# K and Q of the first attention: projected once a batch and spread by DMA

## The diff under test

The stacked weights stay for group 0 of the first batch only. Otherwise K and Q are projected once a batch for all 16 heads (three passes each, in group 2 of the batch before; for the first batch ahead of the first step), split into a high and a low half, written to device memory in six DMAs of 128 x 512 elements (K high twice and low once, Q high twice and low once) and fetched for each group by two DMAs into its stacks; the rows of constants are written there once. The weights of the second attention are loaded behind the first fetch. The values are projected in group 0 rather than 1, and the statistics of the next batch are taken one tile at a time in group 0. The transposes of the output go to the other set of banks, ScalarE copies them out (`keep_rows`) and GpSimd, not VectorE, divides. TensorE gets 14 products of the identity around the first transposes, and 27 more of 128 x 512 that nothing reads: three behind each of segments 0 and 2 to 7 of the first step, and behind segments 1 and 3 of the second.

```diff
-    c.wqa_hi = c.sb("wqa_hi", [P, GROUPS, P], F32R)
-    c.wka_hi = c.sb("wka_hi", [P, GROUPS, P], F32R)
+    c.w0_hi = c.sb("w0_hi", [P, 2, P], F32R)
+    c.wa_hi = c.sb("wa_hi", [P, 3, P], F32R)
...
 def set_constants(c, pool):
+    pool.memset(c.stack[:, 1, :].bitcast(F32), 1.0).then_inc(c.set_const, 1)
+    pool.memset(c.q_stack[:, 1, :].bitcast(F32), 0.0).then_inc(c.set_const, 1)
...
 def orders_a():
-    n_order, t_order = [], [("LN", 0)] + [(w, n) for n in range(2) for w in "KQ"]
+    n_order, t_order = [], [("LN", 0), ("K0", 0), ("Q0", 0), ("KF", 0), ("QF", 0)]
...
+            if i == 1:
+                n_order += [("V", b)] if own and g == 0 else []
...
             if i == 4:
-                t_order += [("K", s + 2)] if s + 2 < STEPS else []
+                t_order += [("K", b + 1)] if own and g == 2 and b + 1 < B else []
             if i == 6:
-                t_order += [("Q", s + 2)] if s + 2 < STEPS else []
+                t_order += [("Q", b + 1)] if own and g == 2 and b + 1 < B else []
...
         def _(pe):
+            def keep_clock_with_identity(count):
+                for _ in range(count):
+                    pe.matmul(ps[:, 7, 0:P], c.ident[:], c.ident[:], start=True, stop=True)
+            def keep_clock_with_weights(count):
+                for _ in range(count):
+                    pe.matmul(ps[:, 7, :], c.wa_hi[:, 0, :], c.xn_hi[:], start=True, stop=True)
+            def project_k(b):
+                pe.wait_ge(c.xn_lo_ok, b + 1)
+                three_passes(pe, t_slot("K", b), (c.wa_hi[:, 0, :], c.wa_lo[:, 0, :]), (c.xn_hi[:], c.xn_lo[:]))\
+                    .then_inc(c.t_ps, 1)
...
             def segment(s, i):
                         if i == 0 and a == 0:
-                            pe.wait_ge(c.ka_ok, s + 1)
-                            pe.wait_ge(c.qa_ok, s + 1)
+                            if s == 0:
+                                pe.wait_ge(c.k0_ok, 1)
+                                pe.wait_ge(c.q0_ok, 1)
+                            else:
+                                pe.wait_ge(c.rows_in, 2 * 16 * s)
...
             def step(s):
                 segment(s, 0)
                 if s >= 3:
                     turn_output(s - 3)
-                if g == 1:
-                    project_values(b)
                 if g == 3 and b > 0:
-                    output_product(b - 1)
+                    turn_batch(b - 1)
+                if s == 0:
+                    keep_clock_with_weights(3)
...
                 segment(s, 1)
+                if g == 0:
+                    project_values(b)
+                if s == 1:
+                    keep_clock_with_weights(3)
...
                 segment(s, 4)
-                if s + 2 < STEPS:
-                    project_k(s + 2)
-                if g == 2 and b > 0:
-                    turn_batch(b - 1)
+                if g == 2 and b + 1 < B:
+                    project_k(b + 1)
+                if g == 3 and b > 0:
+                    output_product(b - 1)
+                if s == 0:
+                    keep_clock_with_weights(3)
...
             pe.wait_ge(c.ident_loaded, 16)
+            keep_clock_with_identity(10)
             turn_input(0)
+            keep_clock_with_identity(4)
             pe.wait_ge(c.w_lo, 1)
-            project_k(0)
+            project_first(0, "K0")
+            project_first(1, "Q0")
             pe.wait_ge(c.w_lo, 2)
-            project_q(0)
-            project_k(1)
-            project_q(1)
+            project_half(0, "KF", c.kf_ps)
+            project_half(1, "QF", c.qf_ps)
...
         def _(dve):
             def step(s):
                     maxima(s, i)
-                    if i == 0 and s >= 3:
-                        divide(s - 3)
-                    if i == 0 and g == 1:
+                    if s == 0 and i == 0:
+                        first_low(1, c.qa_hi, c.qa_lo)
+                    if i == 1 and g == 0:
                         keep_values(b)
+                    if i % 2 and g == 0 and b + 1 < B:
+                        if s == 0 and i == 1:
+                            dve.wait_ge(c.x_loaded, (B - 1) * 16)
+                        ln_one(c, dve, 0, b + 1, i // 2)
+                    if i == 0 and g == 1 and b + 1 < B:
+                        ln_all(c, dve, 0, b + 1)
-                    if i == 2 and g == 1 and b + 1 < B:
-                        ln_statistics(c, dve, 0, b + 1)
...
         def _(act):
+            def keep_rows(g):
+                act.wait_ge(c.t_ps, t_done("O", g))
+                if g > 0:
+                    act.wait_ge(c.oa_div, g)
+                act.activation(c.o_tok[:], ps[:, t_bank(("O", g)), :].rearrange("p (t j d) -> p t j d", t=TILES, j=GROUP)
+                               [:, :, :, 0:HD_A + 1], ACT.Copy).then_inc(c.t_free, 1)
             def step(s):
                 exponentials(s, 0)
+                if s >= 3:
+                    keep_rows(s - 3)
...
-                if s + 2 < STEPS:
-                    keep_k(s + 2)
+                if g == 2 and b + 1 < B:
+                    keep_k(b + 1)
...
         def _(sp):
+            def send_rows(b):
+                sp.wait_ge(c.ka_hi, b + 1)
+                sp.dma_start(rows_of(0, 0), half(0, 0).bitcast(F32)).then_inc(c.rows_out, 16)
+                sp.dma_start(rows_of(0, 2), half(0, 0).bitcast(F32)).then_inc(c.rows_out, 16)
...
+                sp.wait_ge(c.rows_out, 6 * 16 * (b + 1))
+            def fetch_rows(n):
+                g = n % GROUPS
+                if n >= 4:
+                    sp.wait_ge(c.t_ps, t_done("T", SEGS * (n - 3) - 1, 1))
+                sp.dma_start(k_stack(n).bitcast(F32), d["rows"][0][GROUP * g:GROUP * (g + 1)].rearrange("h r n -> (h r) n"))\
+                    .then_inc(c.rows_in, 16)
+                if n >= 3:
+                    sp.wait_ge(c.t_ps, t_done("M", n - 3))
+                sp.dma_start(q_stack(n).bitcast(F32), d["rows"][1][GROUP * g:GROUP * (g + 1)].rearrange("h r n -> (h r) n"))\
+                    .then_inc(c.rows_in, 16)
+                sp.wait_ge(c.rows_in, 2 * 16 * n)
             first_loads_sync(c, sp, d)
-            later_loads(c, sp, d)
...
+            for n in range(STEPS):
+                if n % GROUPS == 0:
+                    send_rows(n // GROUPS)
+                if n > 0:
+                    fetch_rows(n)
+                if n == 1:
+                    later_loads(c, sp, d)
...
         def _(pool):
-            def stack_k(n):
...
-            def stack_q(n):
...
+            def split_k(b):
+                pool.wait_ge(c.t_free, t_done("K", b))
+                if b > 0:
+                    pool.wait_ge(c.rows_out, 6 * 16 * b)
+                pool.tensor_copy(half(0, 0), c.pre[:, 0, :]).then_inc(c.ka_hi, 1)
+                pool.wait_ge(c.ka_hi, b + 1)
+                pool.tensor_tensor(half(0, 1), c.pre[:, 0, :], half(0, 0).bitcast(F32), ALU.subtract).then_inc(c.ka_lo, 1)
+            def divide(g):
...
+                pool.tensor_tensor(c.inv_a[:], c.o_tok[:, :, :, HD_A],
+                                   c.minus_one[:].rearrange("p (t j) -> p t j", t=1).broadcast_to([P, TILES, GROUP]),
+                                   ALU.pow).then_inc(c.oa_inv, 1)
+                pool.wait_ge(c.oa_inv, g + 1)
+                pool.tensor_tensor(c.a_tok[:, :, at:at + BLK].rearrange("p t (j d) -> p t j d", j=GROUP),
+                                   c.o_tok[:, :, :, 0:HD_A],
+                                   c.inv_a[:].rearrange("p t (j a) -> p t j a", a=1)
+                                   .broadcast_to([P, TILES, GROUP, HD_A]), ALU.mult).then_inc(c.oa_div, 1)
...
             def step(s):
                 if s >= 1:
                     split_maxima(s - 1)
+                if s >= 3:
+                    divide(s - 3)
...
-                if s + 2 < STEPS:
-                    stack_k(s + 2)
+                if g == 2 and b + 1 < B:
+                    split_k(b + 1)
...
+    d["rows"] = [nc.dram_tensor("rows_" + w, (HEADS, BLK, S), F32, kind="Internal").ap() for w in "kq"]
```

More of the change, by code:

```diff
@@ L164, in semaphores @@
         "xn_hi_ok", "xn_lo_ok", "x_bias")
[L166 to L169, removed]
+    c.n_ps, c.n_free, c.t_ps, c.t_free, c.oa_ps, c.oa_sb, c.oa_inv, c.oa_div = c.sems(
+        "n_ps", "n_free", "t_ps", "t_free", "oa_ps", "oa_sb", "oa_inv", "oa_div")
+    c.k0_low, c.k0_ok, c.q0_low, c.q0_ok = c.sems("k0_low", "k0_ok", "q0_low", "q0_ok")
+    c.kf_ps, c.qf_ps = c.sems("kf_ps", "qf_ps")
+    c.ka_hi, c.ka_lo, c.qa_hi, c.qa_lo, c.m_hi, c.m_lo = c.sems(
+        "ka_hi", "ka_lo", "qa_hi", "qa_lo", "m_hi", "m_lo")
+    c.rows_set, c.rows_out, c.rows_in = c.sems("rows_set", "rows_out", "rows_in")
     c.vb_ps, c.vb_ok, c.qb_ps, c.qb_hi, c.qb_lo, c.kb_ps = c.sems(
@@ L214, in first_loads_scalar @@
     act.dma_start(c.ident[:], d["ident"]).then_inc(c.ident_loaded, 16)
-    for dst, src in ((c.bka[:], d["bka"]), (c.low_mask[:], d["low_mask"]), (c.bqa[:], d["bqa"])):
```

(169 more changed lines are left out.)

139 lines of the change are left out of this document (65 added, 74 removed).

## The computation

```python
Q, K, V = (proj(Wq, bq), proj(Wk, bk), proj(Wv, bv))
scores = jnp.einsum('bhqd,bhkd->bhqk', Q, K) / sqrt(8)
attn = jax.nn.softmax(scores, axis=-1)
out = jnp.einsum('bhqk,bhkd->bhqd', attn, V)
x = x + out @ Wo.T + bo
```

## Baseline

| | before |
|---|---|
| median of 3 runs (lowest to highest) | 619.58 us (617.13 to 626.25) |
| profiled execution, its time / its span | 617.54 us / 615.7 us |
| mean granted clock of TensorE | 0.959 |
| PE busy | 554.0 us (90%) |
| DVE busy | 518.3 us (84%) |
| ACT busy | 403.4 us (66%) |
| POOL busy | 313.0 us (51%) |
| DVE maxima of the scores (L1043) | 162.7 us, 256 of 685 ns |
| ACT exponentials (L1303) | 141.4 us, 256 of 614 ns |

### Its profile

One profiled execution on the slowest core, in us unless ns is written; L12 is line 12 of the kernel. 1 busy time (PEld: TensorE's weight loads), 2 busy tenths in 40 slices (PEclk: granted clock), 3 DMA queues, 4 the chain that ended last, 5 costly groups with the idle time before them and its releaser, 6 DMA issues. The chain is left out here.

```text
span 615.7 us, 11503 instructions
## 1 busy us (share of the span) xinstructions
PE 554.0 (90%) x3528; PEld 308.3 (50%) x3528; DVE 518.3 (84%) x1375; ACT 403.4 (66%) x1000; POOL 313.0 (51%) x342
## 2 busy tenths in 40 slices
PE   3799999999999899778999999999999999998763
PEld 2343343443444434455556666575655666655542
DVE  4768888989888885599999999999999899999423
ACT  2138888878888776555677676776676766757411
POOL 5654868446344442210765356655366743538440
PEclk9659999999999999897999999999999999999987
DMA  7100000000000000046666667576676676766810
GB/s 249 68 2 0 2 1 1 2 0 1 2 1 2 2 1 1 2 105 165 175 168 168 182 161 202 132 195 160 181 181 163 163 178 177 189 165 173 201 43 17
DMA packets 32782, 61.21 MB, mean 99 GB/s; under 512 B 9425, under 2 KB 15825, under 8 KB 32593
## 3 DMA queue, kind: packets, MB, share of 16 engines
q1 hardware_dynamic: 25808, 46.34, 30.0%
q10 hardware_dynamic: 6912, 14.14, 7.5%
HBM read 4.87 MB, written 1.05 MB: 10 GB/s over the span
## 5 line engine op out<-in xcount | busy, mean ns | idle before, releaser
L1043 DVE TENSOR_REDUCE neg_max<-ps 128x1 f32<-128x512 f32 x256 | 162.7, 685 | 24.6 <-PE ps L698 21.6
L1303 ACT ACTIVATE probs<-ps 128x512 f32<-128x512 f32 x256 | 141.4, 614 | 35.8 <-PE ps L705 35.6
L1367 ACT ACTIVATE probs<-ps,neg_max_b 128x128 f32<-128x128 f32 (+3 forms) x256 | 133.1, 532 | 28.7 <-DVE neg_max_b L1124 27.7
L1135 DVE STREAM_TRANSPOSE probs<-probs 128x128 f32<-128x128 f32 (+3 forms) x256 | 115.0, 487 | 6.7 <-ACT probs L1367 6.2
L1124 DVE CUSTOM_DVE_ANT_0 ps<-ps,causal_mask 128x128 f32<-128x128 f32 (+3 forms) x256 | 117.7, 501 | 3.4 <-PE ps L820 3.2
L820 PE MATMUL ps<-stack 64*128 64x128 f32 (+3 forms) x768 | 94.2, 351 | 6.8 <-ACT probs L1367 6.2
L698 PE MATMUL ps<-stack,q_stack 32*128 32x512 f32 x256 | 77.9, 524 | 9.4 <-DVE neg_max L1043 7.7
L820 PEld LDWEIGHTS ps<-stack 64*128 64x128 f32 x768 | 57.9, 187 | 55.1 <-ACT probs L1367 39.6
L705 PE MATMUL ps<-q_stack,stack 32*128 32x512 f32 x256 | 76.2, 501 | 1.2 <-DVE xn_lo L1079 1.2
L728 PE MATMUL ps<-probs,v_a 128*32 128x512 f32 x512 | 69.8, 617 | 4.4 <-ACT probs L1303 3.2
L698 PEld LDWEIGHTS ps<-stack,q_stack 32*128 32x128 f32 x256 | 29.5, 192 | 83.1 <-DVE neg_max L1043 62.6
(11 more groups left out here) (148 smaller groups left out, 964.2 us busy)
## 6 DMA issues: line engine op xcount, KB each, us to landing
probs<-probs SPq DMA_DIRECT2D x260, 104.0 KB, 2.6
q_stack<-probs SPq DMA_DIRECT2D x120, 104.0 KB, 2.6
probs<-probs ACTq DMA_DIRECT2D x92, 104.0 KB, 2.8
q_stack<-probs ACTq DMA_DIRECT2D x40, 104.0 KB, 2.8
v_b<-in_wb SPq DMA_DIRECT2D x1, 1536.0 KB, 7.9
x_res<-in_x SPq DMA_DIRECT2D x4, 256.0 KB, 4.2
out<-x_res SPq DMA_DIRECT2D x4, 256.0 KB, 2.4
bvb<-in_bvb SPq DMA_DIRECT2D x1, 512.0 KB, 6.6
```

The costliest lines, as they stand in the source:

```text
L1043: dve.tensor_reduce(c.neg_max[:, s % 2, j + a, qt:qt + 1], ps[:, n_bank(("N", s, i, a)), :], AX_X, ALU.max, negate=True).then_inc(c.n_free, 1)
L1135: dve.transpose(to, p_rows(i)[:, a, :].rearrange("p (k g q) -> p k g q", g=QUADS, q=SQ))\
L1303: act.activation(probs(j + a, kt), ps[:, t_bank(("T", n, a)), :], ACT.Exp, scale=SCALE_A)\
L1367: act.activation(p_rows(i)[:, a, :], ps[:, 2 * (i % 2) + a, 0:w], ACT.Exp, scale=-1.0, bias=c.neg_max_b[:, h, i:i + 1], accum_out=c.sum_b[ ...
```

## A guess before measuring

The prediction took VectorE's maxima, about 11 us of a 13.0 us group, as the bound; 13 (projections) + 6 (opening clock) - 2 (handover) = 17 us, from 619.6 to about 602 us, range 590 to 614 us.

## Measured

The edit saved 1.2% of the run time.

The kernel after takes 615.0 us (median of 20 runs, 607.8 to 620.4) against 620.2 us of the kernel before (20 runs, 617.1 to 627.9). Over the fast runs of either kernel (a slow one is more than 1.5% above the fastest of its kernel) the ratio is 0.9875, with a 95% interval of 0.9852 to 0.9898: 1.25% faster, 7.7 us. The medians lie 5.2 us apart and the two profiled spans 2.3 us. The profiled execution took 615.24 us, with a span of 613.4 us (before: 617.54 and 615.7).

The account below looks back on a forecast made before the run.

Parts of the forecast that it names:

- 13 us from the projections: First attention's groups: eleven pairs of K and Q projections leave TensorE, 17.6 us, of which three quarters reach the end.
- 6 us from a higher clock in the opening: Opening groups: denser work in 30 to 40 us raises the clock from 0.50 sooner, saving 2 us in each of three.
- 2 us lost at the handover: Behind the first attention's last group: GpSimd now divides and lengthens the handover a little, perhaps 2 us.
- The forecast's own other side: Opening: clock stays low, 27 fillers cost 17 us in VectorE's path, ending near 633 us; slower by over 2%: 0.10.
- floor of 10.96 us a group: First attention: VectorE's sixteen maxima of 685 ns need 10.96 us a group, so nothing below about 11 us.
- TensorE's blocks: Mid first attention: TensorE work, such as 0.8 us projections, between scores VectorE awaits; said to make up 2 us a group.
- The rows' way through memory: Rows' path through memory in the first attention: has about a group's time each, so it should stay hidden.

## Review

### Why the prediction missed: the gain was made, and two parts of the change spent most of it

The forecast was 602 us: 13 us from the projections, 6 us from a higher clock in the opening, 2 us lost at the handover. Measured were 615.0 us and a gain of 7.7 us; the direction was right, the size was not.

The gain that there is comes from the groups in steady work: at a clock of 1.00, groups 3 to 15 of the first attention's sixteen take 158.3 us where they took 166.5, 8.2 us less. In the two profiles 5.9 us of it are spent again: the third group ends at 62.9 in place of 59.5 us, and from the end of group 15 to the end of the span it is 392.2 in place of 389.7 us. Both losses are in additions that the change brought along, the 27 unread products of the opening and the division on GpSimd. With the products left out and the last group's division back on VectorE, and nothing else touched, the kernel took 603.5 us, a ratio to before of 0.970 in place of 0.9875. Its profile is 10.9 us shorter than that of before, 8.3 us in groups 3 to 15 and 2.7 us in the opening; the rest of the 18 us that the ratio stands for lies in executions that left no profile. That it comes near the forecast's 602 us is luck, as the terms are others. What each of the two is worth on average stays open: with one of them mended alone the kernel took 611.0 and 612.9 us, neither apart from after by its times.

**The opening: the wrong sign.** The step was "denser work there should raise it sooner", 6 us to gain. In the profile of after the granted clock fell to 0.50 (the lower of its levels, 1.2 GHz) at 18 us and rose at 55 us; before the change it was low from 20 to 47 us. From 20 to 34 us TensorE's records filled the stretch, 14.00 of 14.00 us, and the clock stayed low. The Trainium skill, in "TensorE: Matmul & The Clock Gate", section "What's actually happening", says that "the default state is throttled, and activity releases the throttle"; this stretch does not agree. At the low clock the unread products made TensorE the bottleneck: the first two groups took 32.0 us with them and 24.1 and 22.9 us in two profiles without them, at a clock nearly as low. One profile of the same opening kept the full clock to 36 us, and there the two groups took 22.0 us, with VectorE busy for 21.8; in the four others with that opening the clock fell at 16 to 18 us and they took 32.0 to 32.8 us. So the products cost 8 to 10 us there when the clock falls early, and nothing when it doesn't. A little can come back in the third group, 13.5 to 14.7 us long with the products, 14.0 and 17.7 us without: it ended at 62.3 to 63.2 us with them and at 54.5 and 56.8 us without, which leaves 5.5 to 8.7 us lost. What makes it fall in one execution and not in another stays open: in two of these profiles TensorE's program and, within 0.05 us, its start times from 8 to 17 us were the same. Nor is it settled whether the products hold the clock up now and then: one profile of five with them kept it, none of three without them (that of before among them), which is too few to tell. The forecast's own other side had named this (low clock, the products in VectorE's path, 17 us) and had taken it for unlikely; its price was about twice too high.

**The steady groups: right sign, over-sized.** The step was that VectorE's sixteen maxima set a floor of 10.96 us a group, that the other 2 us were "TensorE's blocks", and that three quarters of the 17.6 us of projections taken from TensorE, 13 us, would reach the end. Groups 3 to 15 gained 8.2 us, and groups 3 to 13, where all but two of the eleven pairs of projections went, 7.1 us. Nine pairs put back on TensorE alone lengthened groups 3 to 13 by 1.2 us; with ScalarE's evictions it was 2.2 us; the divisions put back on VectorE cost 2.6 us. So the step that failed is that the 2 us were TensorE's blocks. The floor was misread as well: the maxima's records overlap and keep VectorE busy for about 10.2 us a group, and its other work, 10.7 us in groups 3 to 13 before, was left out of it. VectorE was busy there for 123.5 of 140.3 us before and for 117.2 of 133.2 us after, and its idle time hardly changed, 16.8 and 16.0 us. That VectorE's lighter load made the gain does not follow from this: with the divisions back it was idle for 12.3 us only. If the shares of the projections and the divisions add up, 2.3 of the 7.1 us have no shown cause.

**The handover: right mechanism, and nearly the right size.** The step was that GpSimd's division behind the last group costs "perhaps 2 us". TensorE's transposes of the last batch came 7.8 us behind those of the last group's output, in place of 3.2: ScalarE's copy came behind other work and GpSimd's power took 2.9 us where VectorE's reciprocal takes 0.25 us, so TensorE waited 4.6 us. Toward the end of the wait the granted clock fell to 0.50, for 6.8 us. From the end of group 15 to the end of the span the loss was 2.5 us, and 2.9 and 3.0 us in two other profiles with this division (6.6 us in a third, where the clock was low for some 4 us longer); in three profiles with the last division on VectorE it was 0.1 to 0.3 us. The Trainium skill, in "GPSIMD Engine Reference", section "4.1 Engine selection", wants elementwise work on VectorE and calls GpSimd about twice as slow for two inputs; the multiplication here agrees in direction (0.42 against 0.29 us, 1.4 times), the power against the reciprocal is nearly twelve times.

**The rows' way through memory: right.** The step was that the rows have about a group's time and stay hidden. No wait of TensorE's products for the fetched rows stands out in the profile of after: fetches land in a median of 2.7 and 3.0 us, and the first ones were issued at 21.2 and 21.6 us for a group whose first score products began at 34.1 us.

### What to carry to other kernels

Work added to hold a clock up has to be priced at the low clock, in the path where it lies, because it may be paid there without the clock answering. When an operation moves off a busy engine, look at its last instance too: in mid-kernel a slow engine has a whole group's time for it, at the end of a stage the next stage waits. And when a bottleneck's floor is worked out, put in all that the engine does there, not only its largest line.

### What the runs showed that was not expected

The granted clock's low stretch in the opening varies from execution to execution: 7 us in one profile (36 to 43 us), and 27 to 38 us in the other seven, that of before among them. After's twenty times fit with that: eight lie from 607.8 to 609.9 us, twelve from 612.1 to 620.4 us. That the opening divides them is not shown, as only one execution of after, of the longer kind, left a profile.

With the clock at 1.00, groups 3 to 13 are nearly the same in every execution: 133.2, 133.2, 133.2 and 133.1 us in the four profiles whose groups 3 to 13 have the same work, while their spans lie between 604.8 and 613.4 us. A stretch at one clock told apart differences of 1 us that the total could not.
